# A two-block transformer with top-k cross attention: weighted sums in two halves of the keys, the O copy one step later, the end and the bank rotation rearranged

## The chip, the cores and the metric

One core of a Trainium2 chip. The time is the device time of one execution in microseconds (us). Lower is better.

## The reference, cut to what matters

The input is x, 4 batches of 256 tokens with 128 channels, a condition vector for each batch, and a context of 512 tokens for each batch. Every attention has 16 heads of 8 channels. Four things are computed one after the other: shifted window self attention; cross attention on the context that keeps the 16 largest of the 512 scores of each query; a gated MLP; and a second cross attention on the layer-normed context with a plain softmax. What the change touches are the two cross attentions:

```python
# first cross attention, the "top-k stage"
scores = einsum('bqhd,bkhd->bhqk', q, k) / sqrt(8)
top_s, top_i = top_k(scores, 16)
attn = softmax(top_s)
o = einsum('bhqk,bhqkd->bqhd', attn, vg)          # vg: v at top_i
x = x + (o @ w_co + b_co) * g_mca
...
# second cross attention, the "last stage"
attn = softmax(einsum('bqhd,bkhd->bhqk', q, k) / sqrt(8))
x = x + (einsum('bhqk,bkhd->bqhd', attn, v) @ Wp + bp)
```

## The kernel before, in words

The work is one long software pipeline of steps u = 0 to 139 (`STEPS`), written out for each engine by hand; the engines meet through semaphores alone, and each engine runs its instructions in the order in which the program lists them. Steps 0 to 63 start the 64 head pairs of the top-k stage, 64 to 127 those of the last stage, and the rest drain. There are 16 steps for each batch b; k is the step within the batch. One pair is two heads for 128 queries; two pairs make a quad i = u // 2, and four quads fill one output tile tau of 128 tokens (8 tiles in each stage).

What one step does in the top-k stage:

- TensorE writes the scores of pair u+1 into two banks, one for each head (`score`, L1218). It waits until VectorE has read the bank.
- VectorE (`select`) reads them four times for each head: the 8 largest (MAX8, L958), these taken out (MATCH_REPLACE8, L962), the next 8 (L971), these taken out (L974). What was taken is marked in `s2`.
- TensorE turns the marks back into the key-major layout (`marks`, L1262 and L1266) and adds the scores computed with swapped operands (`score_T`, L1275) for pair u-2. Even steps first carry the row maxima over to the queries (`augment`, L1237, L1238 and L1240).
- ScalarE takes the exponential of pair u-3 (`exp_pair`, L692) and, in even steps, copies the augmented queries (L688).
- TensorE multiplies the exponentials with the values (`weighted`, L1316): 16 fp32 matmuls for a quad, which the trace shows as 32. In the top-k stage all four quarters of the keys come in one odd step (`weighted_part`), in the last stage quarters 0 and 1 come in one step and 2 and 3 in the next.
- After four quads ScalarE copies the sums O out of bank 4 (`o_gathered`, L701). `o_back` (L1331), `o_evicted` (L707), `o_reciprocal` on VectorE (L938), `o_normed` on GpSimd (L439), `o_turn` (L1339), `o_turned` (L712), `project_out` (L1348) and an addition end the tile, spread over steps by `tail`.

In the last stage VectorE only takes a row maximum for each head (`maxima`, L981), there are no marks, and the turned scores of pair u-4 go through three banks (2, 3, 6), so `marks` waits for an exponential (L696) of the pair before. The straight scores use banks 0 and 1 up to step 92 and rotate through banks 7, 0 and 1 from step 93 (`S_ROTATE`).

Between these, other work of the batches is placed by step: self attention of batch b+1 at k = 0 to 11 (its weighted sums `pv_self`, L1107, at k = 9, of which VectorE waits for the reciprocal, L942, in the midst of its selection); the MLP of batch b-1 from k = 13 (its turned input), 14 to 17 (`mlp_up`) and 19 (`mlp_down`, L1366); context keys and values of the last stage at steps 52 to 63 (`K_AT`); and the queries of the last stage: statistics on VectorE at the steps of `D_STATS`, rstd on ScalarE and normalization on GpSimd (L408) one step later, a transpose at `D_TURN` (L1026), the projection (`q_last`, L1372) and its four copies on ScalarE (L618) one step after that.

The drain, in TensorE's order: quad 60's weighted sums; `o_back` of tile 14; turned scores of pair 123; `augment`; pairs 124 and 125 together; quad 61; `o_turn` 14; pairs 126 and 127 together; quad 62; projection 14; quad 63; then tile 15: copy of O, `o_back`, `o_evicted`, reciprocal, norm on GpSimd, `o_turn`, `o_turned` on ScalarE, projection, addition on VectorE (L993), and two DMAs on SP's queue.

## Time and profile before

| what | us |
|---|---|
| runs: median | 554.35 |
| runs: lowest, highest | 553.95, 559.35 |
| the profiled execution, its own time | 557.61 |
| its span in the trace | 555.9 |

The profiled execution's own time is 1.7 us more than its span, for what lies around the first and the last instruction. It lies 3.3 us above the median of the runs and below the highest. Its mean granted TensorE clock is 0.927 of full speed. In the rows, PE is TensorE, DVE is VectorE, ACT is ScalarE, POOL is GpSimd; PEld are TensorE's weight loads. In a timeline a row is: start, duration, engine, line, operation, written and read tiles, shapes, count, and in brackets the idle time before it with what ended that.

### The profile page before, as it was taken

How to read it: one execution, taken by the hardware profiler on the slowest of the kernel's cores; microseconds unless marked ns; L12 is line 12 of the kernel's file. 1: busy time of each engine (PE TensorE's matmuls, PEld its weight loads, DVE VectorE, ACT ScalarE, POOL GpSimd, SP SyncE). 2: the span in 40 equal slices, each digit the busy share in tenths (PEclk: the TensorE clock that was granted, in tenths of full speed). 3: DMA queues.
4: the chain of work that ended last, by engine and by line, in shares of the span. 5: the costliest groups of instructions: out<-in, count | busy, mean ns of one | idle time of the engine just before them, and what ended most of it. 6: DMA issues, size and time to landing. Idle time of an engine off the chain costs nothing.

```text
span 555.9 us, 15414 instructions
## 1 busy us (share of the span) xinstructions
PE 490.9 (88%) x6479; PEld 344.6 (62%) x6479; DVE 454.0 (82%) x1117; ACT 290.9 (52%) x585; POOL 120.6 (22%) x179
## 2 busy tenths in 40 slices
PE   6769898888988989898989798799989999999995
PEld 3444565665555766665656566567666776777774
DVE  2948989989999799999899999999466466667660
ACT  1455243524453357744356645557567856556564
POOL 7124210140110032212031525122421420000000
PEclk9766679969899699999899999999999999999997
DMA  8200000000000000000000000000000000000000
GB/s 212 79 1 1 1 2 1 3 0 3 1 1 1 2 3 1 2 2 1 1 2 2 2 1 2 1 2 2 2 2 2 2 6 7 7 4 8 6 8 11
DMA packets 6576, 5.53 MB, mean 10 GB/s; under 512 B 518, under 2 KB 6188, under 8 KB 6508
## 3 DMA queue, kind: packets, MB, share of 16 engines
q1 hardware_dynamic: 5944, 3.42, 2.4%
q8 instruction: 52, 0.85, 0.6%
q0 software_dynamic: 240, 0.85, 0.5%
q10 hardware_dynamic: 324, 0.27, 0.2%
q14 instruction: 16, 0.13, 0.1%
HBM read 4.02 MB, written 0.52 MB: 8 GB/s over the span
## 4 chain that ended last, share of the span: by engine, by line
DVE 54%; PE 20%; issue 19%; ACT 3%; DMA 1%; POOL 1%; SPq 1%; POOLq 0%; DVEq 0%
DVE s L962 13%; DVE s L974 13%; DVE top_c L958 12%; DVE top L971 11%; PE wide L1218 5%; PE bank L1316 3%; PE wide L1275 2%; DMA x<-in_x 1%; PE bank L1107 1%; DVE early L946 1%; PE wide L1266 1%; PE bank L1080 1%; PE bank L1331 1%; PE bank L1366 1%; ACT pT L696 1%
## 5 line engine op out<-in xcount | busy, mean ns | idle before, releaser
L1218 PE MATMUL wide<-kc_m,qc_z 32*128 32x512 f32 x256 | 105.9, 695 | 22.2 <-DVE s L962 21.1
L981 DVE TENSOR_REDUCE top_l<-wide 128x1 f32<-128x512 f32 x104 | 68.0, 686 | 43.7 <-PE wide L1218 36.4
L692 ACT ACTIVATE pT<-wide 128x1024 f32<-128x1024 f32 x64 | 65.3, 1020 | 54.9 <-PE wide L1275 54.9
L958 DVE MAX8 top_c<-wide 128x8 f32<-128x512 f32 x128 | 82.2, 684 | 8.1 <-PE wide L1218 8.1
L962 DVE MATCH_REPLACE8 s<-top_c,wide 128x512 f32<-128x512 f32 x128 | 86.1, 680 | 0.0
L974 DVE MATCH_REPLACE8 s<-top,s 128x512 bf16<-128x512 f32 x128 | 85.5, 675 | 0.0
L1275 PE MATMUL wide<-q_aug,kc_m 32*128 32x128 f32 x1024 | 84.0, 303 | 0.0
L971 DVE MAX8 top<-s 128x8 f32<-128x512 f32 x128 | 81.2, 675 | 0.0
L1275 PE MATMUL wide<-q_aug,early 32*128 32x128 f32 x680 | 72.1, 284 | 0.1
L1275 PEld LDWEIGHTS wide<-q_aug,kc_m 32*128 32x128 f32 x1024 | 69.1, 196 | 0.0
L696 ACT ACTIVATE pT<-wide 128x512 f32<-128x512 f32 x85 | 48.5, 595 | 31.4 <-PE bank L1275 15.9
L1275 PEld LDWEIGHTS wide<-q_aug,early 32*128 32x128 f32 x680 | 60.3, 186 | 0.3 <-ACT pT L696 0.3
L1218 PEld LDWEIGHTS wide<-kc_m,qc_z 32*128 32x128 f32 x256 | 34.7, 198 | 34.3 <-issue 29.9
L688 ACT ACTIVATE q_aug<-bank 128x128 f32<-128x128 f32 x32 | 8.9, 278 | 79.8 <-PE bank L1238 79.8
L1275 PE MATMUL bank<-q_aug,early 32*128 32x128 f32 x344 | 48.7, 283 | 0.4 <-ACT pT L696 0.4
L1218 PE MATMUL wide<-early,qc_z 32*128 32x512 f32 x124 | 41.1, 639 | 3.9 <-ACT pT L696 2.6
L1262 PE MATMUL wide<-low_b,ones_b 32*128 32x512 bf16 x128 | 25.7, 398 | 18.7 <-ACT pT L692 18.6
L1266 PE MATMUL wide<-diag,s 128*128 128x128 bf16 x512 | 41.8, 227 | 0.0
L1275 PEld LDWEIGHTS bank<-q_aug,early 32*128 32x128 f32 x344 | 40.7, 186 | 0.6 <-ACT pT L696 0.6
L1316 PE MATMUL bank<-pT,v_l 128*9 128x128 f32 x1024 | 39.2, 274 | 1.3 <-ACT pT L696 0.7
L1266 PEld LDWEIGHTS wide<-diag,s 128*128 128x128 bf16 x512 | 30.4, 101 | 15.3 <-issue 15.3
L1316 PE MATMUL bank<-pT,v_c 128*9 128x128 f32 x1024 | 38.0, 295 | 0.0
(221 smaller groups left out, 901.9 us busy)
## 6 DMA issues: line engine op xcount, KB each, us to landing
ctx_tok<-in_ctx SPq DMA_DIRECT2D x1, 768.0 KB, 10.2
w_cond<-in_L_xcond_w_ada POOLq DMA_DIRECT2D x1, 576.0 KB, 4.5
w_m<-in_L_xcond_w_m SPq DMA_DIRECT2D x1, 512.0 KB, 4.2
x<-in_x SPq DMA_DIRECT2D x1, 256.0 KB, 5.8
ctx_tok<-in_ctx SPq DMA_DIRECT2D x1, 256.0 KB, 8.2
w_m<-in_L_xcond_w_m SPq DMA_DIRECT2D x1, 256.0 KB, 4.1
out<-x SPq DMA_DIRECT2D x4, 64.0 KB, 1.6
w_qkv<-in_L_xcond_w_qkv ACTq DMA_DIRECT2D x1, 192.0 KB, 5.4
```

What stands on the lines that cost most here:

```text
L692: s_.activation(pT[:, (u // 2) % 2, u % 2, :], wide[1][:], ACT.Exp, scale=SCALE).then_inc(expd, 1)
L696: s_.activation(pT[:, (u // 2) % 2, u % 2, j * LC:(j + 1) * LC], turned_bank(u, j), ACT.Exp, scale=SCALE).then_inc(exp_tile, 1)
L958: v.max(top_c[:, jj, rows], bank[j]).then_inc(mx, 1)
L962: v.match_replace(s1[:, j, :], top_c[:, jj, rows], bank[j], TAKEN).then_inc(mr, 1)
L971: v.max(top2[:, j, :], s1[:, j, :]).then_inc(mx2, 1)
L974: v.match_replace(s2[:, u % 3, j, :], top2[:, j, :], s1[:, j, :], TAKEN).then_inc(taken, 1)
L981: v.tensor_reduce(top_l[:, jj, at:at + 1], score_bank(u, j), AX_X, ALU.max).then_inc(mx, 1)
L1218: mm(score_bank(u, j), q[rows], k[rows], start=True, stop=True).then_inc(sc_mm, 1)
L1262: mm(bank[2 + j], ones_b[rows, :], low_b[rows, :], start=True, stop=False)
L1266: mm(bank[2 + j][:, n], s2[:, u % 3, j, n], diag[:], start=False, stop=False)
L1275: last = mm(turned_bank(u, j)[:, n], k[rows, n], q_aug[rows, i % 2, :], start=u >= NPAIR, stop=(c == KC - 1) or u >= NPAIR)
L1316: last = mm(bank[4][32 * r:32 * r + DV, jj * P:(jj + 1) * P], v_ctx[s][:, b % NBUF[s], c, 4 * r + jj, :], pT[:, i % 2, r // 2, (r % 2) * L ...
```

## The change

In the top-k stage a quad's weighted sums are issued in two halves, in two steps that follow one another, and O is copied at step 8 tau + 12 in place of 8 tau + 11. The statistics of the last stage's queries move from steps 64 and 85 to 53 and 84 (batches 1 and 3), the transposes from 69, 73 and 88 to 56, 72 and 86 (batches 1, 2 and 3), with other places for the queries of batches 1 and 2, since those of batch 1 are now made while the top-k stage still reads its own. The MLP of batch 3 starts one step earlier. The banks of the straight scores rotate from step 89. The loops end after step 126, and the rest of the last stage is written out: quad 63's exponentials get a place of their own (`exps_of`), so that quads 61, 62 and 63 are summed one after the other; pairs 123, 124 and 127 are scored alone, 125 and 126 together; tile 15 uses bank 7 (`tail_bank`); and norm and `o_turned` of tiles 14 and 15 are on VectorE. The diff, cut to its core (the other hunks use `tail_bank`, `C_TURN` and `turned_scores`, which is `marks` and `score_T` without straight scores):

```diff
         SP_VECS, ACT_VECS = VECTORS[0:1] + VECTORS[3:8], VECTORS[1:3] + VECTORS[8:]
         N_VEC = 16 * (len(VECTORS) + 1)
 
-        STEPS = 2 * NPAIR + 12
-
-        DRAIN = 2 * NPAIR - 4
+        STEPS = 2 * NPAIR - 1
 
         def turned_pairs(u):
 
-
-            if u >= 2 * NPAIR:
-                p = DRAIN + 2 * (u - 2 * NPAIR)
-                return (p, p + 1) if p < 2 * NPAIR else ()
             p = u - 2 if u < NPAIR + 2 else u - 4
...
 
-            if u < NPAIR + 5:
-                i, late = divmod(u - 5, 2)
-                return (i, range(KC)) if late == 0 and 0 <= i < NPAIR // 2 else None
+            i, late = divmod(u - 5, 2)
+            if 0 <= i < NPAIR // 2:
+                return i, (2 * late, 2 * late + 1)
             i, late = divmod(u - 7, 2)
...
                 return tau
-            return {(127, 0): 14, (129, 2): 14, (131, 3): 14, (135, 0): 15, (137, 2): 15, (139, 3): 15}.get((u, at))
+            return None
 
         def gathered_tile(u):
-            tau, k = divmod(u - 11, 8)
+            tau, k = divmod(u - 12, 8)
             if k == 0 and 0 <= tau < NT:
                 return tau
...
         def turn_bank(b, r):
             return bank[r] if b == 0 else bank[7]
 
+        C_TURN = (13, 13, 13, 12)
+
         def mlp_up_at(u):
 
-            b, k = divmod(u - 14 - PER_B, PER_B)
-            return (b, k) if 0 <= b < B and k < 4 else None
+            for b in range(B):
+                k = u - PER_B * (b + 1) - C_TURN[b] - 1
+                if 0 <= k < 4:
+                    return b, k
+            return None
 
         def mlp_down_at(u):
-            b, k = divmod(u - 19 - PER_B, PER_B)
-            return b if 0 <= b < B and k == 0 else None
+            for b in range(B):
+                if u == PER_B * (b + 1) + C_TURN[b] + 6:
+                    return b
+            return None
 
         aug_bank = bank[5][:, 0:P]
 
...
             return bank[2 + j] if p < NPAIR else (bank[2], bank[3], bank[6])[(2 * p + j) % 3]
+
+        def exps_of(i):
+
+            return pT[:, i % 2] if i < NPAIR - 1 else early[:, 0:4 * LC].rearrange("p (s n) -> p s n", s=2)
+
+        def tail_bank(tau):
+            return bank[5] if tau < 2 * NT - 1 else bank[7]
 
         def last_bank(b):
             return bank[6] if b == 0 else bank[7]
 
         K_AT = 3 * PER_B + 4
 
-        D_STATS = {48: 0, 64: 1, 69: 2, 85: 3}
-        D_TURN = {50: 0, 69: 1, 73: 2, 88: 3}
-        S_ROTATE = 93
+        D_STATS = {48: 0, 53: 1, 69: 2, 84: 3}
+        D_TURN = {50: 0, 56: 1, 72: 2, 86: 3}
+        S_ROTATE = 89
 
         def last_q(b, jj):
 
-            return qc_z[:, b, jj, :] if b < 2 else kc_m[:, b - 2, jj, 0:L]
+            return qc_z[:, 0, jj, :] if b == 0 else kc_m[:, b // 3, jj, L * (b == 2):L * (b == 2) + L]
 
         def score_bank(u, j):
 
-            return bank[j] if u < S_ROTATE else (bank[7], bank[0], bank[1])[(2 * u + j) % 3]
+            return bank[j] if u < S_ROTATE else (bank[7], bank[0], bank[1])[(2 * (u - S_ROTATE) + j) % 3]
 
         def s_bank(b, r):
...
                 act.wait_ge(scT_mm, u + 1)
                 s_.activation(pT[:, (u // 2) % 2, u % 2, :], wide[1][:], ACT.Exp, scale=SCALE).then_inc(expd, 1)
 
+            def exp_tiles(u):
+                exp_tile_of(u, 0)
+                exp_tile_of(u, 1)
+
             def exp_tile_of(u, j):
                 act.wait_ge(tile_mm, 2 * (u - NPAIR) + j + 1)
-                s_.activation(pT[:, (u // 2) % 2, u % 2, j * LC:(j + 1) * LC], turned_bank(u, j), ACT.Exp,
+                s_.activation(exps_of(u // 2)[:, u % 2, j * LC:(j + 1) * LC], turned_bank(u, j), ACT.Exp,
                               scale=SCALE).then_inc(exp_tile, 1)
 
             def o_gathered(tau):
...
                         keys_out("l", c)
                     if stage == 2:
                         values_out("l", c)
+
+            end = 2 * NPAIR
+            for p in range(end - 6, end - 2):
+                exp_tiles(p)
+            o_evicted(2 * NT - 2)
+            exp_tiles(end - 2)
+            exp_tiles(end - 1)
+            o_gathered(2 * NT - 1)
+            o_evicted(2 * NT - 1)
 
 
         @block.vector
...
                 if u in D_STATS:
                     dve.wait_ge(C_x, D_STATS[u] + 1)
                     stats("D", D_STATS[u])
+
+            def last_normed(tau):
+                dve.wait_ge(o_rd, tau + 1)
+                dve.wait_ge(oT_mm, tau - 1)
+                v.tensor_tensor(o_tok[:, tau % 2, :].rearrange("p (h d) -> p h d", h=H), o_raw[:, tau % 2, :, 0:D],
+                                r_den[:, tau % 2, :].unsqueeze(2).broadcast_to([P, H, D]), ALU.mult).then_inc(o_norm, 1)
+
+            def last_turned(tau):
+                dve.wait_ge(oT_mm, tau + 1)
+                v.tensor_scalar(oT[:, tau % 2, :], tail_bank(tau)[:, P:2 * P], col(b1kv + 1), None,
+                                ALU.add).then_inc(oT_set, 1)
+
+            maxima(2 * NPAIR - 1)
+            q_augmented(NPAIR - 1)
+            o_reciprocal(2 * NT - 2)
+            last_normed(2 * NT - 2)
+            last_turned(2 * NT - 2)
+            o_reciprocal(2 * NT - 1)
+            last_normed(2 * NT - 1)
+            added(2 * NT - 2)
+            last_turned(2 * NT - 1)
+            added(2 * NT - 1)
 
 
         @block.tensor
...
                     pe.wait_ge(expd, u)
                 if u == NPAIR:
                     pe.wait_ge(kv["l"]["v_set"], B)
-                elif NPAIR < u <= DRAIN:
+                elif NPAIR < u < 2 * NPAIR - 4:
                     pe.wait_ge(exp_tile, 2 * (u - NPAIR) - 1)
-                elif u == DRAIN + 1:
+                elif u == 2 * NPAIR - 4:
                     pe.wait_ge(mx, 4 * NPAIR)
-                elif u == DRAIN + 2:
-                    pe.wait_ge(exp_tile, 2 * (DRAIN - 1 - NPAIR) + 2)
-                elif u == DRAIN + 3:
-                    pe.wait_ge(exp_tile, 2 * (DRAIN - NPAIR) + 2)
+                elif u > 2 * NPAIR - 4:
+
+                    pe.wait_ge(exp_tile, 2 * (u - 3 - NPAIR) + 2)
                 if u < NPAIR:
                     pe.wait_ge(taken, 2 * (u + 1))
                     if u == 0:
...
                     for r in range(RG):
                         last = mm(bank[4][32 * r:32 * r + DV, jj * P:(jj + 1) * P], v_ctx[s][:, b % NBUF[s], c, 4 * r + jj, :],
-                                  pT[:, i % 2, r // 2, (r % 2) * LC + c * P:(r % 2) * LC + (c + 1) * P],
+                                  exps_of(i)[:, r // 2, (r % 2) * LC + c * P:(r % 2) * LC + (c + 1) * P],
                                   start=(c == 0), stop=(c == KC - 1))
                 if quarters[-1] == KC - 1:
...
                 if u in D_TURN:
                     if D_TURN[u] == 0:
                         pe.wait_ge(qc_set, 4 * B)
-                    elif D_TURN[u] == 2:
-                        pe.wait_ge(ql_set, 4 * 2)
                     else:
-                        pe.wait_ge(M_yout, D_TURN[u] // 2 + 3)
+                        pe.wait_ge(M_yout, D_TURN[u] + 1)
                     turn_tiles("D", D_TURN[u], last_bank(D_TURN[u]))
                 if u - 1 in D_TURN:
                     q_last(D_TURN[u - 1])
...
 
+            end = 2 * NPAIR
+            weighted(NPAIR - 4, range(KC))
+            turned_scores((end - 5,))
+            augment(NPAIR - 1)
+            turned_scores((end - 4,))
+            turned_scores((end - 3, end - 2))
+            o_back(2 * NT - 2, end + 1, range(JJ))
+            turned_scores((end - 1,))
+            weighted(NPAIR - 3, range(KC))
+            weighted(NPAIR - 2, range(KC))
+            weighted(NPAIR - 1, range(KC))
+            o_turn(2 * NT - 2, end + 1)
+            o_back(2 * NT - 1, end + 1, range(JJ))
+            project_out(2 * NT - 2, end + 1)
+            o_turn(2 * NT - 1, end + 1)
+            project_out(2 * NT - 1, end + 1)
+
 
```

## Rows read from the trace of the kernel before

**Rows 1.** The page: busy time of each engine; clock by slices.
```profile
PE 490.9 (88%) x6479; PEld 344.6 (62%) x6479; DVE 454.0 (82%) x1117; ACT 290.9 (52%) x585; POOL 120.6 (22%) x179
...
PEclk9766679969899699999899999999999999999997
```

**Rows 2.** Windows: us, busy of PE, PEld, DVE, ACT, POOL, granted clock.
```profile
43.00:389.00 346.00, 304.76 (x3654) 210.78 (x3653) 335.27 (x818) 171.83 (x335) 82.94 (x112) 0.92 0.01 2
...
397.00:473.00 76.00, 72.45 (x1109) 52.14 (x1111) 43.88 (x91) 49.80 (x110) 18.10 (x27) 1.00 0.02 4
```

**Rows 3.** Timeline of DVE, top-k stage, steps 6, 13, 25 and 41.
```profile
77.64 1.30 DVE L958 MAX8 top_c<-wide 128x8 f32<-128x512 f32 x2 [0.97 <-PE wide L1218]
...
118.58 0.25 DVE L938 RECIPROCAL r_den<-o_raw 128x16 f32<-128x16 f32 x1 [0.82 <-ACT o_raw L707]
...
186.15 0.35 DVE L942 RECIPROCAL early<-early 128x32 f32<-128x32 f32 x1 [3.45 <-ACT early L601]
...
273.18 0.35 DVE L942 RECIPROCAL early<-early 128x32 f32<-128x32 f32 x1 [1.65 <-ACT early L601]
```

**Rows 4.** Timeline of PE, step 25.
```profile
179.49 1.90 PE L1316 MATMUL bank<-pT,v_c 128*9 128x128 f32 x32
...
182.05 3.61 PE L1107 MATMUL bank<-v_pairs,early 128*64 128x18 f32 x64
```

**Rows 5.** Windows: one stretch at the lower clock, columns as in rows 2.
```profile
178.00:191.60 13.60, 13.60 (x149) 10.35 (x146) 9.47 (x27) 2.48 (x5) 1.08 (x2) 0.50 0.01 2
```

**Rows 6.** Timeline of PE: steps 9 and 23.
```profile
93.90 2.05 PE L1107 MATMUL bank<-v_pairs,early 128*64 128x18 f32 x64
...
172.11 0.66 PE L1218 MATMUL wide<-kc_m,qc_z 32*128 32x512 f32 x1 [1.37 <-DVE s L962]
```

**Rows 7.** Timeline of DVE, step 48 and the start of 49.
```profile
312.42 0.47 DVE L825 BATCH_NORM_STATS2 st_D<-x 128x6 f32<-128x128 f32 x2
...
313.02 1.26 DVE L958 MAX8 top_c<-wide 128x8 f32<-128x512 f32 x2
```

**Rows 8.** Timeline of PE, steps 66 to 68.
```profile
397.00 1.72 PE L1218 MATMUL wide<-early,qc_z 32*128 32x512 f32 x4 [0.48 <-DVE top_l L981]
...
398.65 1.06 PE L1316 MATMUL bank<-pT,v_c 128*9 128x128 f32 x32
...
403.62 0.66 PE L1218 MATMUL wide<-early,qc_z 32*128 32x512 f32 x1 [0.61 <-DVE top_l L981]
```

**Rows 9.** Timeline of PE and ACT, steps 69 to 71.
```profile
406.09 0.41 PE L1026 MATMUL bank<-ident,xn_D 128*128 128x128 f32 x2
...
409.09 1.92 ACT L618 ACTIVATE qc_z<-bank,b_ql,zq 128x256 f32<-128x256 f32 x4
...
411.55 0.69 PE L1218 MATMUL wide<-early,qc_z 32*128 32x512 f32 x1 [0.68 <-ACT pT L696]
```

**Rows 10.** Timeline of DVE, POOL and PE, steps 85 and 86.
```profile
449.30 0.47 DVE L825 BATCH_NORM_STATS2 st_D<-x 128x6 f32<-128x128 f32 x2
...
452.54 1.57 POOL L408 TENSOR_SCALAR xn_D<-x,mv_D,rs_D 128x128 f32<-128x128 f32 x2 [5.99 <-ACT rs_D L557]
...
450.34 0.63 PE L1316 MATMUL bank<-pT,v_l 128*9 128x128 f32 x16
```

**Rows 11.** Timeline of PE, ACT, POOL and DVE, the end.
```profile
538.76 1.08 PE L1331 MATMUL bank<-ident,w_cond 128*128 128x36 f32 x8
...
539.77 1.16 PE L1275 MATMUL wide<-q_aug,early 32*128 32x128 f32 x16
...
547.42 1.06 PE L1316 MATMUL bank<-pT,v_l 128*9 128x128 f32 x32 [0.70 <-ACT pT L696]
...
549.20 1.19 PE L1331 MATMUL bank<-ident,w_cond 128*128 128x36 f32 x8 [0.72 <-ACT w_cond L701]
...
551.08 0.41 POOL L439 TENSOR_TENSOR o_tok<-o_raw,r_den 128x128 f32<-128x128 f32 x1 [10.13 <-DVE r_den L938]
...
553.30 0.29 DVE L993 TENSOR_TENSOR x<-bank,xp 128x128 f32<-128x128 f32 x1 [2.30 <-PE bank L1348]
```

More of the change, by code:

```diff
@@ L284, in turned_bank @@
         def turned_bank(p, j):
-            if p >= DRAIN:
-                return (bank[6], bank[2], bank[0], bank[1], bank[3], bank[7], bank[6], bank[2])[2 * (p - DRAIN) + j]
+            if p >= 2 * NPAIR - 4:
+                return (bank[0], bank[1], bank[7], bank[6], bank[2], bank[3], bank[0], bank[1])[2 * (p - 2 * NPAIR + 4) + j]
             return bank[2 + j] if p < NPAIR else (bank[2], bank[3], bank[6])[(2 * p + j) % 3]
+        def exps_of(i):
+            return pT[:, i % 2] if i < NPAIR - 1 else early[:, 0:4 * LC].rearrange("p (s n) -> p s n", s=2)
+        def tail_bank(tau):
+            return bank[5] if tau < 2 * NT - 1 else bank[7]
         def last_bank(b):
@@ L706, in o_evicted @@
                     act.wait_ge(o_norm, tau - 1)
-                s_.activation(o_raw[:, tau % 2], bank[5][:, P:P + H * DV].rearrange("p (h e) -> p h e", h=H),
+                s_.activation(o_raw[:, tau % 2], tail_bank(tau)[:, P:P + H * DV].rearrange("p (h e) -> p h e", h=H),
                               ACT.Copy).then_inc(o_out, 1)
@@ L749, in _ @@
                         exp_tile_of(p, 1)
-                if gathered_tile(u) == 2 * NT - 1:
-                    o_gathered(2 * NT - 1)
                 if b < B - 1 and 3 <= k <= 6:
@@ L795, in _ @@
                         rstd("C", b - 1)
-                    if k == 13:
+                    if k == C_TURN[b - 1]:
                         modulated("C", b - 1, bank[7][:, 0:L])
@@ L992, in added @@
                 dve.wait_ge(xp_set[3], t // 2 + 1)
-                v.tensor_tensor(x[:, t, :], bank[5][:, 2 * P:3 * P], xp[:, t, :], ALU.add).then_inc(x_new, 1)
+                v.tensor_tensor(x[:, t, :], tail_bank(tau)[:, 2 * P:3 * P], xp[:, t, :], ALU.add).then_inc(x_new, 1)
             for u in range(STEPS):
@@ L1284, in scores_both @@
                 pairs = turned_pairs(u)
-                straight = u + 1 < 2 * NPAIR
                 for p in pairs:
                     marks(p)
-                if straight:
-                    ready(u + 1)
-                    score(u + 1, 0)
+                ready(u + 1)
+                score(u + 1, 0)
                 for c in (0, 1):
@@ L1293, in scores_both, with turned_scores @@
                         score_T(p, c)
-                if straight:
-                    score(u + 1, 1)
+                score(u + 1, 1)
                 for c in (2, 3):
+                    for p in pairs:
+                        score_T(p, c)
+            def turned_scores(pairs):
+                for p in pairs:
+                    marks(p)
+                for c in range(KC):
                     for p in pairs:
@@ L1325, in o_back @@
                     pe.wait_ge(y_out, tau)
-                elif tau > NT:
+                elif NT < tau < 2 * NT - 1:
                     pe.wait_ge(x_new, tau)
                 pe.wait_ge(aug_set, augments_before(u))
-                heads = bank[5][:, P:P + H * DV].rearrange("p (r j e) -> p r j e", r=RG, j=JJ)
+                heads = tail_bank(tau)[:, P:P + H * DV].rearrange("p (r j e) -> p r j e", r=RG, j=JJ)
                 for jj in heads_of:
@@ L1338, in o_turn @@
                 pe.wait_ge(aug_set, augments_before(u))
-                t_.transpose(bank[5][:, P:2 * P], o_tok[:, tau % 2, :], ident[:]).then_inc(oT_mm, 1)
+                t_.transpose(tail_bank(tau)[:, P:2 * P], o_tok[:, tau % 2, :], ident[:]).then_inc(oT_mm, 1)
             def project_out(tau, u):
@@ L1347, in project_out @@
                 w = wco_g[:, t // 2, :] if stage == 0 else w1_p[:]
-                mm(bank[5][:, 2 * P:3 * P], oT[:, tau % 2, :], w, start=True, stop=True).then_inc(y_mm, 1)
+                mm(tail_bank(tau)[:, 2 * P:3 * P], oT[:, tau % 2, :], w, start=True, stop=True).then_inc(y_mm, 1)
             def mlp_up(b, kk):
@@ L1425, in _ @@
                         q_cross(b + 1)
-                if 1 <= b <= B and k == 13:
+                if 1 <= b <= B and k == C_TURN[b - 1]:
                     if b < B - 1:
@@ L1429, in _ @@
                     elif b == B - 1:
-                        pe.wait_ge(M_yout, b - 1)
+                        pe.wait_ge(ql_set, 4 * 2)
                     else:
```

## The prediction

> **What bounds the kernel now.** I read the page first: TensorE is busy 88% of the span and VectorE 82% [rows 1], which names no bound, so I split the span into windows by stage. In the top-k stage, 43 to 389 us, VectorE is busy 335.27 of 346.00 us; in the first part of the last stage it has 43.88 of 76.00 and TensorE 72.45 [rows 2]. So the first 346 us follow VectorE, and all that can be won there is its 10.7 us of idle time, while from step 64 on the time follows TensorE with ScalarE's exponentials. Then I looked for where VectorE's idle time sits: not spread, but in a few steps. In step 6 it waits 0.97 us for scores, in step 13 0.82 for the O copy, in steps 25 and 41 3.45 and 1.65 for the self attention's sums [rows 3]. Then why TensorE is late just there: in step 25 it needs 1.90 us for a quad's weighted sums and 3.61 for `pv_self` [rows 4], in a stretch of 13.60 us in which the granted clock is 0.50, the 1.2 GHz level, and TensorE is never idle [rows 5]. The same 64 matmuls took 2.05 in step 9 at the full clock [rows 6], and there VectorE did not wait. In other steps TensorE waits for VectorE, 1.37 us before step 23's scores [rows 6]. Ten slices show less than 9 tenths of the clock, nine of them in the first half [rows 1]. So TensorE's work in the top-k stage costs nothing while its clock is up, and is the bound in heavy steps at 1.2 GHz.
>
> **The change, part by part.** I sum against the profiled execution, 557.61 us (span 555.9 and 1.7 around it), and go over to the median of the runs, 554.35, at the end.
>
> *Halves.* A whole quad takes 1.90 at the low clock [rows 4]; a half moves out of the odd step, 0.95. It lands in the even step before or after, behind `augment`, where TensorE otherwise waits for an exponential. In odd steps the half stands ahead of `pv_self` and `o_back`, for which VectorE waits. I give back 0.95 in step 6, 0.82 in step 13 (the whole wait), 0.95 in step 25, and 0.7 in step 41, of which only part ran at the low clock: 3.4 in all. Bounds: nothing, if those executions meet no low clock there, and the four waits whole, 6.9, if TensorE comes early enough. The O copy one step later stands on ScalarE behind an exponential, and TensorE needs it only in the next step, 5 us on: nothing. If that cover goes, it is a copy with its handovers, 0.72 a tile (548.48 to 549.20 at the end [rows 11]).
>
> *Halves where TensorE is the bound.* Quads 30 and 31 fall in steps 65 to 68. A whole one took 1.06 at full clock [rows 8], a half takes 0.63 [rows 10], so each odd step is 0.43 shorter, and the second halves fill the waits of 0.48 and 0.61 for VectorE [rows 8]: −0.9. Bounds: 0 (if the second half sticks out) to −1.1.
>
> *A rule to weigh.* Rows first: two halves of 0.63 are 1.26 against 1.06 whole [rows 8, 10], 0.20 more a quad, 6.4 for 32. TensorE waits in such steps [rows 6], so I count 0. The Trainium skill, page "TensorEngine Tiling (Array Packing)", section Tiling Modes, says that changing the tiling mode drains TensorE; a quad of 128-row products between 32-row ones is such a change, and each half adds one. By the rule alone the sum would be 6.4 worse; no row here separates the drain from the matmuls.
>
> *Queries of batch 1 in the top-k stage.* The statistics now fall in a VectorE-bound step. In step 48 such statistics begin at 312.42, and the next selection at 313.02 [rows 7]: +0.6, between 0 and 0.8. The transpose (0.41) leaves step 69; what follows it starts 0.34 after it, of which I take 0.25. The four copies on ScalarE, 1.92 long, held back the exponential for which TensorE waited 0.68 before step 72's scores [rows 9]; I take 0.7. The projection itself ended inside a wait: 0. Together −1.0, bounds −0.3 and −1.6. In steps 56 and 57 these copies stand on ScalarE beside the context keys; a step there has 5 us and TensorE waits in it, so 0.
>
> *Batches 2 and 3, MLP of batch 3, bank rotation.* All moved by one or two steps, nothing removed. What is queued: statistics in step 84 in place of 85, normalization on GpSimd for 1.57, then the transpose. Before, 449.30 (statistics) to 454.11 (end of GpSimd) was 4.8 us [rows 10], and the transpose came two steps later still. Now two steps lie between statistics and transpose. A step is 76.00 / 29 = 2.6 us here [rows 2]; if the chain starts so much earlier, GpSimd ends at 451.5, and quad 39's half, ahead of the transpose, ends at 450.97 [rows 10]: TensorE waits about 0.5. Behind it stand the next scores, for which VectorE waits. Against it, with three banks TensorE no longer waits for a row maximum between a step's two scores (about 0.4 in each of two or three steps, an estimate from the step lengths in the timeline). I take +0.1, bounds −1 and +1.5.
>
> *The end.* TensorE, from 537.76 us: quad 60 1.06; pair 123 1.16; pair 124 1.16 with `augment` under it; pairs 125 and 126, on different quarters of the array, 1.16 again; `o_back` 1.08; pair 127 1.16; quads 61 to 63 3.18: 9.96, so 547.7, less some 0.06 for each of eight seams, 547.3; before, quad 63 ended at 548.48 [rows 11]. −1.0, if ScalarE has its last exponential by 546.3; where quad 63 keeps the wait of 0.70 it shows now [rows 11], only −0.3. Then the same copy and `o_back` (1.19). The norm's 0.41 on GpSimd becomes some 0.29 on VectorE, as the addition [rows 11], with one crossing between engines less and `o_turned` cheaper too: −0.5, bounds 0 and −0.9 (with the clock still up). Tile 14's addition comes just ahead of tile 15's, and its DMA with it on SP's queue; 0. Together −1.5.
>
> **Sum:** −3.4 +0.6 −0.9 −1.0 +0.1 −1.5 = −6.1: 551.5 us for an execution like the profiled one. The median lies 3.3 below that execution, and the only part that differs with the clock is VectorE's waits of [rows 3]: an execution that is 3.3 shorter has about step 25's wait less, so the halves give back about half, 1.7. Then −4.4 from 554.35: 549.95, said as 550.0.
>
> **The rivals.**
>
> A. The clock stays up in front of steps 25 and 41, since the even steps ahead of them now have a half quad where TensorE idled. For it: step 9 at full clock [rows 6] made VectorE wait for nothing. Against: TensorE's total work and idle time are the same. The waits of 3.45 and 1.65 [rows 3] go whole, less the 1.65 counted: 3.4 more; for the median's executions about 3: 547.
>
> B. Slower: the clock falls ahead of every `pv_self`. The odd step before it, 23, now has half a quad less, and its wait of 1.37 [rows 6] grows to about 1.8. It decides where the granted clock is 0.50 when step 9's, 25's or 41's `pv_self` starts. Price: each then costs like step 25, 3.45 less the half's 0.95: step 9 adds 2.5, step 41 goes from 0.95 (1.65 less 0.7) to 2.5 and adds 1.55, and step 25 adds 2.5 for the median's executions, which have little of it: 6.55 on 550.0, 556.5. Against: the windows before had as long waits and many kept the clock.
>
> C. The moved parts bring nothing: step 86's wait and those behind it eat 1.5, quad 63 keeps its wait (0.7), and norms on VectorE save nothing (0.5): 552.6.
>
> D. The doubled changes of tiling land on the path: 6.4 on top of 550.0, 556.4. By the skill's page above this could be; the waits of TensorE in ordinary steps [rows 6] speak against it.
>
> **How the numbers follow.** Forecast 0.51 (own range 547.5 to 552), A 0.17, C 0.19, B 0.09, D 0.04. One per cent, about what a measurement of this kernel can tell from no change, is 548.8 and 559.9. Faster by more: nearly all of A and a third of the forecast's case, 0.34; slower by more: only the far side of B and D, 0.03; the rest 0.63. The range leaves out the low end of A and most of B and D: 545.8 to 555.5.
>
> **What would show it.** VectorE's waits in steps 6 and 13 under 0.1 and in step 25 shorter by 0.95 if that stretch is again at 0.50; step 65 to 68 shorter by 0.9; no wait of 0.68 before step 72's scores; a wait of about 0.5 for GpSimd's xn_D in step 86; quad 63's sums ending 1.0 earlier and 0.5 less from the last `o_back` to the last addition. I am wrong if VectorE idles more than 10.7 us between 43 and 389, or the part from step 96 on, left alone up to 126, changes.

## The result and the profile after

The changed kernel takes 549.63 us (median of 20 runs, 544.93 to 557.11); the kernel before, beside it, 558.02 (20 runs, 553.95 to 563.35). The ratio is 0.983 with a 95% interval of 0.9803 to 0.9857: 1.7% faster, 8.4 us by the medians and 9.5 by the ratio. An execution over 1.5% above the fastest of its kernel counts as slow and is left out of the ratios, and the profiled executions of e2, e6 and e10 below are such slow ones. The forecast of 550.0 lies on the time, but it stood on a median of 554.35 from three runs; against 558.02 the change brought 8.4 us, where I had forecast 4.4.

The two profiled executions lie further apart, 557.61 and 545.16: that of the changed kernel is the second shortest of its 20. The page of the changed kernel, lines as in [rows 1]:

```profile
PE 494.6 (91%) x6479; PEld 340.9 (63%) x6479; DVE 454.8 (84%) x1121; ACT 290.8 (54%) x583; POOL 119.6 (22%) x177
...
PEclk9765878997997999999999899999999999999998
```

Busy times are almost the same; what went is idle time. The windows of the two stages, and of one stretch at the low clock (columns as in [rows 2]):

```profile
42.40:380.90 338.50, 309.46 (x3654) 206.70 (x3655) 335.78 (x822) 175.01 (x341) 84.24 (x114) 0.93 0.01 2
388.20:463.90 75.70, 72.96 (x1148) 52.85 (x1143) 45.20 (x95) 48.79 (x107) 16.76 (x25) 1.00 0.02 4
167.90:174.70 6.80, 6.54 (x49) 4.27 (x50) 6.80 (x17) 1.79 (x3) 0.00 (x0) 0.50 0.00 0
```

VectorE has 335.78 us of work in the top-k stage as before (335.27, and the statistics of batch 1), but the stage is 338.50 long, not 346.00: its idle time fell from 10.7 to 2.7 us. Its timeline shows what is left, against the four waits of [rows 3]; the line numbers have moved by 20 or so (L978 is MAX8, L982 and L994 MATCH_REPLACE8, L966 the window maxima of the self attention):

```profile
75.47 1.29 DVE L978 MAX8 top_c<-wide 128x8 f32<-128x512 f32 x2 [0.86 <-PE wide L1260]
...
79.01 0.69 DVE L966 TENSOR_REDUCE early<-early 128x8 f32<-128x512 f32 x1 [0.92 <-ACT early L606]
...
115.64 0.24 DVE L958 RECIPROCAL r_den<-o_raw 128x16 f32<-128x16 f32 x1
...
179.71 0.35 DVE L962 RECIPROCAL early<-early 128x32 f32<-128x32 f32 x1 [0.83 <-ACT early L610]
...
264.22 0.34 DVE L962 RECIPROCAL early<-early 128x32 f32<-128x32 f32 x1
```

Step 6 still waits (0.86 and 0.92), step 13 no longer, step 25 0.83 for 3.45, step 41 no longer. TensorE in steps 23 and 25 (it writes a step's scores one step ahead):

```profile
168.16 1.19 PE L1260 MATMUL wide<-kc_m,qc_z 32*128 32x512 f32 x1 [1.78 <-DVE s L982]
...
176.20 0.62 PE L1361 MATMUL bank<-pT,v_c 128*9 128x128 f32 x16
...
177.18 2.05 PE L1149 MATMUL bank<-v_pairs,early 128*64 128x18 f32 x64
```

Before, `pv_self` took 3.61 [rows 4] in a stretch at 0.50; now the low stretch (167.9 to 174.7) ends ahead of it, it takes 2.05, and VectorE waits 0.83. That place is not the work of the halves: `pv_self` of step 25 took 2.05 in every profile but that of the kernel before, with whole quads too (e2, e9 below). So of the fall from 3.45 to 0.83 a good part is where the low clock fell.

From step 64 on I took the first row maximum of each step as its mark. Before and after: steps 64 to 69 15.44 and 14.83, 69 to 72 7.96 and 6.99, 72 to 93 54.26 and 53.39, 93 to 126 68.68 and 68.68. TensorE in step 66, where the second half now stands, and in step 86, where the queries of batch 3 are turned, with GpSimd's part of it:

```profile
388.44 1.71 PE L1260 MATMUL wide<-early,qc_z 32*128 32x512 f32 x4
390.08 0.62 PE L1361 MATMUL bank<-pT,v_c 128*9 128x128 f32 x16
...
440.35 0.62 PE L1361 MATMUL bank<-pT,v_l 128*9 128x128 f32 x16
441.11 0.41 PE L1068 MATMUL bank<-ident,xn_D 128*128 128x128 f32 x2
```
```profile
439.40 1.57 POOL L417 TENSOR_SCALAR xn_D<-x,mv_D,rs_D 128x128 f32<-128x128 f32 x2 [5.15 <-ACT rs_D L566]
```

GpSimd ends at 440.97, just as the half does, so the wait of 0.5 that I had feared is not there. And the end, as [rows 11]:

```profile
535.39 1.06 PE L1361 MATMUL bank<-early,v_l 128*9 128x128 f32 x32
...
537.16 1.08 PE L1376 MATMUL bank<-ident,w_cond 128*128 128x36 f32 x8 [0.46 <-ACT w_cond L714]
...
538.89 0.29 DVE L1040 TENSOR_TENSOR o_tok<-o_raw,r_den 128x128 f32<-128x128 f32 x1
...
540.02 0.80 PE L1393 MATMUL bank<-w_p,oT 128*128 128x128 f32 x2 [0.44 <-DVE oT L1045]
...
540.85 0.29 DVE L1013 TENSOR_TENSOR x<-bank,xp 128x128 f32<-128x128 f32 x1 [0.89 <-PE bank L1393]
```

Quad 63's sums end at 536.45 and the last addition at 541.14, 4.69 apart; before it was 548.48 and 553.59, 5.11. Both ends met the low clock, though not for the same time (at 0.50 from 550.0 on before, from 539.9 on here), so the 0.42 between them holds some of that. Where it came later still, as in e2, the last projection took 0.49 in place of 0.80 and the distance was 4.39:

```profile
553.89 0.49 PE L1393 MATMUL bank<-w_p,oT 128*128 128x128 f32 x2 [0.44 <-DVE oT L1045]
```

The sum over the two executions is then: start of the first MAX8 0.7 earlier (43.12, 42.42), top-k stage −7.7, steps 64 to 93 −2.45, from step 126 to the end −1.6; −12.45, the difference of the spans.

### The profile page after: what moved, and what is told of

Same layout as the page of the kernel before. It is cut to its first block, busy times and chain, and to the rows that moved or that the text cites. A ratio compares the mean times of both kernels' runs of the same rounds, so it can differ in the third digit from the quotient of the medians.

```text
span 543.4 us, 15414 instructions
## 1 busy us (share of the span) xinstructions
PE 494.6 (91%) x6479; PEld 340.9 (63%) x6479; DVE 454.8 (84%) x1121; ACT 290.8 (54%) x583; POOL 119.6 (22%) x177
## 4 chain that ended last, share of the span: by engine, by line
DVE 53%; PE 39%; ACT 4%; issue 2%; POOL 1%; POOLq 0%; DVEq 0%
DVE s L994 13%; DVE s L982 13%; DVE top_c L978 12%; DVE top L991 11%; PE wide L1260 8%; PE bank L1361 7%; PE wide L1316 5%; PE bank L1316 2%; PE bank L1376 2%; PE bank L1260 2%; PE bank L1282 1%; DVE early L966 1%; PE wide L1307 1%; PE wide L1073 1%; PE bank L1159 1%
## 5 line engine op out<-in xcount | busy, mean ns | idle before, releaser
L1260 PE MATMUL wide<-kc_m,qc_z 32*128 32x512 f32 x256 | 104.4, 689 | 24.3 <-DVE s L982 23.1
L1001 DVE TENSOR_REDUCE top_l<-wide 128x1 f32<-128x512 f32 x102 | 66.7, 685 | 42.6 <-PE wide L1260 34.5
L978 DVE MAX8 top_c<-wide 128x8 f32<-128x512 f32 x128 | 82.1, 683 | 6.5 <-PE wide L1260 6.4
L982 DVE MATCH_REPLACE8 s<-top_c,wide 128x512 f32<-128x512 f32 x128 | 86.1, 679 | 0.0
L994 DVE MATCH_REPLACE8 s<-top,s 128x512 bf16<-128x512 f32 x128 | 85.4, 675 | 0.0
L1316 PE MATMUL wide<-q_aug,kc_m 32*128 32x128 f32 x1024 | 82.8, 300 | 0.0
L709 ACT ACTIVATE pT<-wide 128x512 f32<-128x512 f32 x82 | 46.8, 594 | 30.3 <-PE wide L1316 15.2
L1260 PE MATMUL wide<-early,kc_m 32*128 32x512 f32 x140 | 55.4, 640 | 0.5 <-ACT pT L709 0.3
L1316 PE MATMUL bank<-q_aug,early 32*128 32x128 f32 x336 | 47.5, 283 | 0.0
L1361 PE MATMUL bank<-pT,v_c 128*9 128x128 f32 x1024 | 43.1, 290 | 0.0
L1361 PE MATMUL bank<-pT,v_l 128*9 128x128 f32 x992 | 38.0, 274 | 0.6
L1361 PEld LDWEIGHTS bank<-pT,v_c 128*9 128x9 f32 x1024 | 22.4, 93 | 18.6 <-issue 13.8
```

Source lines behind the costliest of these rows:

```text
L709: s_.activation(exps_of(u // 2)[:, u % 2, j * LC:(j + 1) * LC], turned_bank(u, j), ACT.Exp, scale=SCALE).then_inc(exp_tile, 1)
L978: v.max(top_c[:, jj, rows], bank[j]).then_inc(mx, 1)
L982: v.match_replace(s1[:, j, :], top_c[:, jj, rows], bank[j], TAKEN).then_inc(mr, 1)
L994: v.match_replace(s2[:, u % 3, j, :], top2[:, j, :], s1[:, j, :], TAKEN).then_inc(taken, 1)
L1001: v.tensor_reduce(top_l[:, jj, at:at + 1], score_bank(u, j), AX_X, ALU.max).then_inc(mx, 1)
L1260: mm(score_bank(u, j), q[rows], k[rows], start=True, stop=True).then_inc(sc_mm, 1)
```

## The experiments

Theories at first: H, the halves are most of the gain; R, they are not. Within H: L (H1 in the first runs), what counts is the half less just ahead of `pv_self` and the O copy; P (H2 in the first runs), what counts is that TensorE's work is evenly spread and its clock up in heavy steps. "Stage" is the time from the first MAX8 to the first row maximum in the profiled execution (before 346.2, changed kernel 338.5); ratios are to the kernel before, executed beside each group of runs (17 times, medians 559.57 for e1 to e4, 560.52 for e5 to e8, 557.48 for e9 to e12), so that ratios are to be compared and not times. A stage is that of one execution, which can lie far from the median of its kernel:

| run | median (executions) | the profiled one |
|---|---|---|
| e1_halves | 553.89 (6) | 547.49 |
| e2_whole | 556.62 (12) | 558.72 |
| e3_even | 549.81 (6) | 547.14 |
| e4_fill4 | 550.71 (6) | 548.53 |
| e5_local | 561.53 (12) | 558.95 |
| e6_others | 554.51 (6) | 558.34 |
| e7_hybrid | 551.05 (6) | 550.78 |
| e9_fillb | 558.64 (12) | 562.43 |
| e10_hybfill | 551.26 (6) | 556.45 |
| e8_late23, e11_rot92, e12_endpool | profiled only | 549.88, 545.66, 550.69 |

**e1_halves, e2_whole: the halves alone, and all but the halves.** e1 is the kernel before with this edit, e2 the changed kernel with its reverse:

```diff
-            if u < NPAIR + 5:
-                i, late = divmod(u - 5, 2)
-                return (i, range(KC)) if late == 0 and 0 <= i < NPAIR // 2 else None
+            i, late = divmod(u - 5, 2)
+            if 0 <= i < NPAIR // 2:
+                return i, (2 * late, 2 * late + 1)
...
-            tau, k = divmod(u - 11, 8)
+            tau, k = divmod(u - 12, 8)
```

> The kernel before with nothing but the halves (a quad of the top-k stage in steps 2i+5 and 2i+6, O copied one step later). Theory H, the halves are most of the gain: VectorE's waits in steps 13 and 41 are gone and the one in step 25 is under 1, the stretch from the first MAX8 to the first row maximum takes 338 to 341 us in place of 346.2, steps 65 to 68 are 0.9 shorter, and the time is 551 to 553.5 where the kernel before has 558.0 (0.987 to 0.992). Rival R, the rest of the change made the difference and the profiled executions differ by chance: the stretch stays above 344 and the ratio is above 0.995.

> The changed kernel with whole quads in the odd steps again and O copied one step earlier. Theory H: 554 to 556 (ratio 0.992 to 0.997), with VectorE waiting over 0.7 us in steps 6 and 13 and over 1 in at least one of steps 25 and 41. Rival R: 550 to 551.5, hardly above the changed kernel's 549.6.

e1: 553.89 us, ratio 0.9862 (0.9791 to 0.9934), stage 338.3. e2: 556.62, 0.9912 (0.9865 to 0.9958), stage 346.4. Window and timeline of VectorE in e1:

```profile
41.10:379.40 338.30, 309.32 (x3650) 205.44 (x3651) 335.19 (x819) 173.33 (x337) 82.80 (x112) 0.92 0.01 2
```
```profile
178.77 0.35 DVE L942 RECIPROCAL early<-early 128x32 f32<-128x32 f32 x1 [0.83 <-ACT early L601]
```

VectorE in e2, steps 9, 29 and 30, where the kernel before had not waited in its profiled execution:

```profile
100.44 0.35 DVE L962 RECIPROCAL early<-early 128x32 f32<-128x32 f32 x1 [1.67 <-ACT early L610]
...
209.18 0.25 DVE L958 RECIPROCAL r_den<-o_raw 128x16 f32<-128x16 f32 x1 [0.82 <-ACT o_raw L720]
...
213.27 1.30 DVE L978 MAX8 top_c<-wide 128x8 f32<-128x512 f32 x2 [1.38 <-PE wide L1260]
```

In these two executions the halves alone give the whole 7.9 us of the stage, and without them nothing of it is there; but e1's is the shortest of its six, and e2's among the longest of its twelve. e2 also waited 1.40 and 1.56 for `pv_self` in steps 25 and 41: with whole quads the same sum of waits turns up, in other steps (none in steps 6 and 13, where theory H had them too). By the ratios, which are the firmer ground, the halves are worth 1.4% alone (0.7 to 2.1), and on top of the rest 0.8% of the 1.7%. H holds, but the 7.9 us are the difference of two executions and not the gain in the median, and the rest of the change, 0.9% by e2 (0.4 to 1.4; just past H's 0.992 to 0.997, on R's side), is no small part. Read step by step above, that rest is 2.8 us, 0.5%: +0.6 in step 53, −0.97, −0.87 and −1.6. The mean clock of e1's stage is 0.92, the same as before [rows 2]: it is not that TensorE's clock is up for longer. In steps 64 to 69 e1 shows 14.84 for 15.44, −0.6; in steps 69 to 93 nothing changes.

**e3_even: the quad whole, in the even step.**

```diff
-                return i, (2 * late, 2 * late + 1)
+                return (i, range(KC)) if late else None
```

> The changed kernel with the whole quad in the even step (2i+6), so that the odd steps with pv_self and o_back have no weighted sums of a quad at all. Theory H1, what counts is TensorE's work ahead of pv_self and o_back in the odd steps: VectorE waits no longer at all in steps 25 and 41, and the top-k stage is as short as the changed kernel's or up to 1.5 us shorter; steps 65 to 68 lose their 0.9 again; 548.5 to 550.5 in all. Rival H2, what counts is that the granted clock is up when those steps come, because TensorE's work is spread evenly over the steps: with odd steps 0.6 us emptier the clock falls more often, the top-k stage is 2 to 5 us longer than the changed kernel's 338.5, and the time is 552 to 555.

549.81 us, ratio 0.9819 (0.977 to 0.9869), stage 340.9. VectorE's timeline:

```profile
153.34 0.69 DVE L966 TENSOR_REDUCE early<-early 128x8 f32<-128x512 f32 x1 [1.30 <-ACT early L606]
...
180.40 0.34 DVE L962 RECIPROCAL early<-early 128x32 f32<-128x32 f32 x1
```

No wait in steps 25 and 41, as H1 says; in their place 2.16 in step 6, 1.30 in step 20 and 0.8 each in steps 29 and 45, so that the stage is 2.4 longer than the changed kernel's, as H2 says. The time is in H1's range; the two are not told apart by it. By the ratio, taking the quad out of the odd steps altogether is as good as halving it, not better.

**e4_fill4, e9_fillb: idle work in light steps.** Ahead of the turned scores in steps 8, 12, 16 and so on, in e4 on the changed kernel, in e9 on the kernel before:

```diff
+                    if u > 2 and u % 4 == 2:
+                        for again in range(2):
+                            for j in (0, 1):
+                                for c in range(KC):
+                                    n = slice(c * P, (c + 1) * P)
+                                    mm(bank[2 + j][:, n], s2[:, u % 3, j, n], diag[:], start=True, stop=True)
```

> The changed kernel with 16 idle products of 128 columns (their result is overwritten) ahead of the turned scores in every fourth step of the top-k stage, where TensorE waits for VectorE. Theory H2, the clock's falls cost what is left: the profile has at most 2 stretches at 0.50 between 86 and 342 us where the changed kernel had 6, VectorE's waits after step 8 are gone, and the time is 546 to 548, with less scatter. Rival H1: the idle products only fill waits (some 1 us in 15 steps) and what is left does not hang on the clock: 549.5 to 551.

> The kernel before, whole quads and all, with 16 idle products of 128 columns ahead of the turned scores in every fourth step of the top-k stage (8, 12, 16, ...), where TensorE waits up to 2.2 us. Theory P, the halves win because TensorE's idle time is spread so that its clock is up in the heavy steps: idle work alone does part of it, the waits of steps 13, 25 and 41 shrink to under 3 together, and the top-k stage takes 339 to 343. Theory L, only the work ahead of pv_self and the O copy counts: the stage stays at 345 to 348.

e4: 550.71, ratio 0.9841 (0.978 to 0.9902), stage 340.5, in the range of H1. The low stretches between 86 and 342 us, six in the changed kernel, became two, and the mean clock of the stage rose to 0.95 from 0.93, but one of the two lies at 254.4 to 261.2, just ahead of `pv_self` of step 41. Window and VectorE's timeline of e4:

```profile
43.10:383.60 340.50, 312.15 (x3878) 215.02 (x3879) 335.85 (x823) 175.63 (x345) 84.34 (x114) 0.95 0.01 2
```
```profile
263.43 1.30 DVE L978 MAX8 top_c<-wide 128x8 f32<-128x512 f32 x2 [1.31 <-PE wide L1260]
...
266.88 0.35 DVE L962 RECIPROCAL early<-early 128x32 f32<-128x32 f32 x1 [0.83 <-ACT early L610]
```

e9: 558.64, ratio 1.0033 (0.9997 to 1.0069), stage 343.6. Its window:

```profile
47.70:391.40 343.70, 308.83 (x3877) 219.81 (x3877) 335.57 (x819) 172.32 (x334) 82.75 (x112) 0.94 0.01 2
```

Here the waits of steps 13, 25 and 41 are 0, 0.89 and 2.26, 3.15 together, and the stage is 2.6 shorter than before: just past what P asked for (3, and 343) and short of L's 345. But the time did not fall: steps 64 to 72 took 2.8 more than in the kernel before, 1.0 of it in step 64, ahead of which the last idle products stand, and the rest in steps 69 to 71, with the clock at 0.50 from 408.7 to 415.5. P's clock form is not borne out by either: with idle work, a clock that is up for more of the stage (0.92 to 0.94, 0.93 to 0.95) does not make the program faster. A small gain, of the size of what the idle products cost themselves, is not excluded. And step 25 of e9, a whole quad ahead of `pv_self`, on VectorE and TensorE:

```profile
186.21 0.35 DVE L942 RECIPROCAL early<-early 128x32 f32<-128x32 f32 x1 [0.89 <-ACT early L601]
```
```profile
182.27 1.06 PE L1322 MATMUL bank<-pT,v_c 128*9 128x128 f32 x32
...
183.68 2.05 PE L1107 MATMUL bank<-v_pairs,early 128*64 128x18 f32 x64
```

The low stretch ended at 180.0 here, ahead of both, and the wait is 0.89 without any half.

**e5_local, e6_others: halves only where `pv_self` stands, and everywhere else.** On the kernel before, with the O copy one step later:

```diff
+            i, late = divmod(u - 5, 2)
+            if 0 <= i < NPAIR // 2:
+                if i % 8 == 2:
+                    return i, (2 * late, 2 * late + 1)
+                return (i, range(KC)) if late == 0 else None
```

e6 has `!=` for `==`.

> The kernel before with halves only for the four quads of the steps with pv_self (9, 25, 41, 57), and O copied one step later; the other 28 quads whole. Theory L, a half less just ahead of pv_self is what counts: VectorE's waits in steps 25 and 41 come to under 1.5 together, and the top-k stage (first MAX8 to first row maximum) takes 338.5 to 341. Theory P, what counts is that the work is even in all steps, so that TensorE's clock does not fall in the long odd steps: the stage stays at 342 to 346.5, with waits of over 0.7 in several heavy steps.

> The kernel before with halves for all quads but those of steps 9, 25, 41 and 57. Theory L: waits as in the kernel before in steps 25 and 41 where the clock is low there, the stage 341 to 345. Theory P: few falls of the clock in front of heavy steps, the stage 337.5 to 340, like all halves (338.3).

e5: 561.53, ratio 1.0039 (1.0004 to 1.0074), stage 346.0: not faster at all. The O copy one step later is in e5 as well, so that alone is not the gain of e1 either. e6: 554.51, 0.989 (0.9833 to 0.9947), stage 344.7. In e5 step 25 waits no more and step 41 0.96, as L says, and yet the stage is as long as before. Window and VectorE's timeline of e5, steps 21 and 22:

```profile
155.50:179.30 23.80, 23.37 (x193) 16.34 (x190) 18.55 (x44) 7.64 (x13) 3.54 (x4) 0.50 0.00 1
```
```profile
165.29 0.25 DVE L940 RECIPROCAL r_den<-o_raw 128x16 f32<-128x16 f32 x1 [2.59 <-ACT o_raw L709]
...
168.48 1.29 DVE L960 MAX8 top_c<-wide 128x8 f32<-128x512 f32 x2 [0.48 <-PE wide L1220]
...
173.28 0.69 DVE L948 TENSOR_REDUCE early<-early 128x8 f32<-128x512 f32 x1 [2.18 <-ACT early L599]
```

A stretch of 23.8 us at 0.50 met steps 20 to 23 instead. L falls in its narrow form: four halves at the steps of `pv_self` bring nothing, and by the ratios the 28 others bring 1.1% of the 1.4% of e1, though the intervals overlap. The stage of e6 speaks for neither: 344.7 lies in L's range (341 to 345) and far from P's (337.5 to 340), but of its 9.0 us of waits 1.6 stand in step 41, as L says, and 7.1 in steps 4 to 7 and 20, with halves; and it is the longest of e6's six executions. In e5 the low clock landed on steps 20 to 23, where the kernel before had not waited in its profiled execution.

**e7_hybrid: the quads of steps 9, 25, 41 and 57 whole in the even step, on the changed kernel.**

```diff
+                if i % 8 == 2:
+                    return (i, range(KC)) if late else None
```

> The changed kernel with the quads of steps 9, 25, 41 and 57 whole in the next, even step, the others in halves. If a half ahead of pv_self still costs where the clock is low: no wait for pv_self in steps 25 and 41, the stage 337 to 338.5, and 548 to 549.5 in all (ratio 0.980 to 0.983). If the emptier steps 9, 25 and 41 bring the clock down, waits of 0.5 to 2 turn up in steps 10, 26 or 42, and the time is 549.5 to 552.

551.05, ratio 0.9828 (0.9771 to 0.9885), stage 338.8. This execution had its low stretch at the same place as the changed kernel's (it starts 125.7 us after the first MAX8; there 125.5), so step 25 compares directly. VectorE in step 25:

```profile
184.63 0.35 DVE L964 RECIPROCAL early<-early 128x32 f32<-128x32 f32 x1 [0.28 <-ACT early L612]
```

0.28 in place of 0.83: with the low stretch in the same place, a half of 0.62 taken from ahead of `pv_self` gives 0.55. That is the local effect as I had pictured it, now by itself, in one execution of each kernel. In the whole program it does not show: stage and time lie just past those of the first expectation (338.5, 549.5), and the waits in steps 10, 26 or 42 of the second did not come.

**e10_hybfill: e7 and e4 together**, tried as a better version.

> The changed kernel with the quads of steps 9, 25, 41 and 57 whole in the even step behind and the 16 idle products in every fourth step: the two variants together. If the falls of the clock and the half ahead of pv_self are what is left: the stage 336.5 to 338, 546 to 548.5 in all, ratio 0.976 to 0.980. If not, 549.5 to 551 as each of them alone.

551.26, ratio 0.9863 (0.9804 to 0.9922), stage 349.4, the longest of all, in the longest of its six executions. Neither expectation has such a stage. Its window:

```profile
146.60:173.80 27.20, 26.60 (x194) 17.57 (x194) 18.89 (x45) 7.77 (x14) 3.53 (x4) 0.50 0.00 1
```

27 us at 0.50, in spite of halves and idle products, met steps 19 to 22; VectorE waited 1.30, 1.77, 2.57, 0.48 and 2.18 in steps 20 to 22. No variant here beats the changed kernel beyond its interval.

**e8_late23, e11_rot92: batches 2 and 3 and the banks.** e8 is the changed kernel with these edits, e11 has the last two only:

```diff
-        C_TURN = (13, 13, 13, 12)
+        C_TURN = (13, 13, 13, 13)
...
-        D_STATS = {48: 0, 53: 1, 69: 2, 84: 3}
-        D_TURN = {50: 0, 56: 1, 72: 2, 86: 3}
-        S_ROTATE = 89
+        D_STATS = {48: 0, 53: 1, 69: 2, 85: 3}
+        D_TURN = {50: 0, 56: 1, 73: 2, 88: 3}
+        S_ROTATE = 92
...
-[(2 * (u - S_ROTATE) + j) % 3]
+[(2 * (u - 89) + j) % 3]
```

> The changed kernel with batches 2 and 3 (statistics, transposes, MLP of batch 3) at their old steps 85, 73, 88, 13 and the three score banks from pair 92. Theory B, the rotation from pair 89 saves TensorE's waits for row maxima and the moved parts cost nothing: steps 72 to 93 take 54.2 as in the kernel before in place of 53.4, all of it lost in steps 86 to 93. Rival: the gain of 0.87 comes from steps 72 to 85 (queries of batch 2 one step earlier): 53.4 to 53.8.

> The changed kernel with nothing but the three score banks from pair 92 in place of 89. Rotation theory: steps 86 to 93 take 17.0 to 17.4 us in place of 16.3, the same 0.9 that the changed kernel won there. Rival, the moved parts of batches 2 and 3 made it: 16.3 to 16.6.

Steps 72 to 93: before 54.26, e8 53.84, e11 53.78, changed kernel 53.39. Turning the banks from pair 92 in place of 93 gives 0.42 (step 92), from 89 in place of 92 another 0.39 (steps 90 and 91), and moving the batches 0.06. Both runs fell between theory and rival (e8 53.84 for 54.2 or at most 53.8; e11 16.68 in steps 86 to 93 for 17.0 or at most 16.6), and the rotation theory is right in kind: 0.8 of the 0.87. VectorE's timeline of e11, steps 90 to 92:

```profile
450.24 1.29 DVE L1001 TENSOR_REDUCE top_l<-wide 128x1 f32<-128x512 f32 x2 [0.47 <-PE wide L1260]
...
452.41 1.29 DVE L1001 TENSOR_REDUCE top_l<-wide 128x1 f32<-128x512 f32 x2 [0.68 <-PE wide L1260]
...
454.63 0.69 DVE L1001 TENSOR_REDUCE top_l<-bank 128x1 f32<-128x512 f32 x1 [0.93 <-PE wide L1260]
```

The changed kernel has these three at 450.13, 452.13 and 454.12: its steps 90 and 91 take 3.99, those of e11 4.39. e8 also lost 1.35 in steps 69 to 72 (8.34 for 6.99), where its clock was at 0.50 from 402.5 to 405.9, and its stage was 341.4: it waited in steps 21 and 22 as e5 did, with halves:

```profile
158.07 0.25 DVE L958 RECIPROCAL r_den<-o_raw 128x16 f32<-128x16 f32 x1 [2.04 <-ACT o_raw L720]
...
166.06 0.69 DVE L966 TENSOR_REDUCE early<-early 128x8 f32<-128x512 f32 x1 [2.18 <-ACT early L606]
```

**e12_endpool: the last two norms on GpSimd.**

```diff
-            last_normed(2 * NT - 2)
-            last_normed(2 * NT - 1)
...
+            o_normed(2 * NT - 2)
+            o_normed(2 * NT - 1)
```

> The changed kernel with the norms of the last two tiles on GpSimd again, as before. By the terms of the prediction this gives back 0.3 to 0.5: from the last quad's sums to the last addition 4.9 to 5.2 us in place of 4.69. Nothing else changes.

Timelines of GpSimd, TensorE and VectorE:

```profile
544.32 0.41 POOL L448 TENSOR_TENSOR o_tok<-o_raw,r_den 128x128 f32<-128x128 f32 x1 [5.22 <-DVE r_den L960]
...
544.78 0.33 PE L1384 MATMUL bank<-ident,o_tok 128*128 128x128 f32 x1 [0.85 <-POOL o_tok L448]
...
546.38 0.29 DVE L1015 TENSOR_TENSOR x<-bank,xp 128x128 f32<-128x128 f32 x1 [0.89 <-PE bank L1393]
```

From the last quad's sums to the last addition 4.85 in place of 4.69: the norm on VectorE is worth 0.16, about half of the least I had expected (0.3). Both executions had the low clock at the last projection (0.80).

## Why the prediction was right, and where it was wrong

*The bound* held. VectorE's work in the stage is 335.2 to 336.4 us in every kernel here, and the stage is that plus its waits; from step 93 to 126, left alone, it is 68.68 or 68.69 in all fourteen profiles.

*Halves in the top-k stage: mis-sized, −3.4 forecast, −7.9 by the two profiled executions, of which e1's was the shortest of six.* Of the waits that I counted, step 13 went whole as said (0.82; it is a wait for the copy behind `o_back`, not for the O copy itself), step 25 fell by 2.6 in place of 0.95, step 41 went whole (1.65 for 0.7), and step 6 gave 0.1 of its 0.95. Waits that I had not listed went too: 1.30 in step 4, 0.95 in step 14, 0.68 in step 26. With a second one of 0.79 in step 6 these are 3.7 of the 10.7 us of idle time, and my upper bound of 6.9 left them out. The step of the prediction that failed is the picture behind the term, that each step keeps its clock and gets its own half back: with whole quads too the low stretch lay elsewhere in e9, and step 25 waited 0.89. e7 shows that this is true where the low stretch stays (0.55 for a half of 0.62); e5 shows that it is not what makes the time.

*The transfer to the median: wrong.* I took the median as 554.35, an execution with fewer waits than the profiled one, and halved the halves' return. Over 20 runs the kernel before has 558.02, like the profiled 557.61. The sum for that execution was −6.1; without my halving 551.9 would have stood against 549.63. Two misses cancelled, which is luck: a base too low by 3.7, and a gain too small by 4.0. My chances were wrong by the same step: 0.63 on "within 1%", where the ratio says 1.7% faster, to which I gave 0.34.

*Halves in steps 65 to 68:* −0.9 forecast, −0.6 measured (e1, 14.84 for 15.44). The odd steps lost 0.44 each as said, but step 64 grew by 0.27 where I had the second halves free.

*Statistics and queries of batch 1:* +0.6 and −1.0 forecast. Step 53, from first MAX8 to first MAX8, is 5.74 long for 5.14 before, and steps 69 to 72 lost 0.97. Right.

*Batches 2 and 3, banks:* +0.1 forecast, −0.87 measured. The gain of the three banks was right (0.8 in two to three steps, e8 and e11); the price of step 86, 0.5, and more behind it, was not there: the chain of statistics and GpSimd was early by just enough. Rival C's first part goes with it.

*The end:* −1.5 forecast, −1.6 measured: quad 63's sums 1.2 earlier for 1.0 (with the parts up to step 126 taken off), and 0.42 for 0.5 behind it. The prediction's own working gave 1.2 for the sums (548.48 less 547.3), and I wrote 1.0. Of the 0.42 the norm is 0.16 (e12); the rest is not separated from the clock.

*The rivals.* A (547, the clock up ahead of steps 25 and 41) is what the profiled execution shows in place, 2.05 for `pv_self`. Its ground, the clock up since light steps carry more, is contradicted in part: e1's mean clock in the stage is the 0.92 of before, idle products (e4, e9) raised the clock without gain, and with whole quads `pv_self` of step 25 took 2.05 as well (e2, e9). B did not come: the wait before step 23's scores grew to 1.78, as B had it, and yet `pv_self` took 2.05 in steps 9, 25 and 41. D did not come either. In e1's stage TensorE is busy for 309.32 us, before 304.76 [rows 2], at the same 0.92 and with the same count of matmuls: up to 0.14 a quad for the second half, of the size of the 0.20 that I weighed, and hidden by its waits. The Trainium skill, page "TensorEngine Tiling (Array Packing)", section Tiling Modes, says that a change of tiling mode drains TensorE; if this is that drain, it lands beside VectorE's work and not on the path.

*What stays open:* why with whole quads in odd steps the low stretches meet heavy steps so often (VectorE's waits in steps 9 to 45 sum to 7.6 us before, 8.8 in e2, 7.2 in e5, 4.1 in e9) and with halves mostly not (0.8 in the changed kernel, e1, e7, e11 and e12, whose stages are 338.3 to 338.8; but 3.2 in e6, 5.7 in e8 and 11.0 in e10). Each of these is one execution, so that a part of the pattern can be chance. The runs show that four quads are not enough and 28 bring most of it, that halving them or moving them whole to the even steps (e3) is equally good, and that neither the clock's mean nor the work ahead of `pv_self` alone explains it.

## What to carry to other kernels

Where a second engine has slack on average but is late in a few heavy steps, take work out of all the steps of the heavy kind, not only out of those where one profile shows waits: here the low clock landed on others in the next execution. Take the base from many runs before a term is scaled down: three runs put it 3.7 us low here, nearly half of the gain in question. Stretches that the low clock does not reach repeat closely (steps 93 to 126 to 0.01 us in all profiles, 72 to 93 to 0.07 between kernels with the same code there), so edits there can be read from one profile. Steps 69 to 72 and the end do not where it reaches them (8.34 for 6.99 in e8), and the top-k stage needs many executions.
